# A decoder layer on eight cores: loads moved between queues, warm-ups cut, causal products merged, products reordered

### What does this kernel compute?

```python
# q, k: 32 maps of size 8; v: 16 heads of size 16
attn = softmax(scaling * q @ k.T + causal)
attn = attn[:, :, 0] - lam * attn[:, :, 1]
out = rms_norm(attn @ v) * g * (1.0 - LAMBDA_INIT)
x = layernorm(x + out @ Wo.T)
# cross attention: the map is 256 x 256, over feature channels
attention = softmax((ctx @ Wq.T + bq) @ (ctx @ Wk.T + bk).T)
x = layernorm(x + einsum('bln,bmn->blm', x, attention))
x = layernorm(x + (silu(x @ w_gate.T) * (x @ w_up.T)) @ w_down.T)
```

### Which lines change?

The keys are loaded from ScalarE's queue at the start, and the second query and key weights from the same queue once the queries are there. The context is issued right behind the queries, without a wait. The up and down weights are issued once the maxima of all four quads have been added. There are 7 warm-up products instead of 10. The causal mask of a head is one product over 64 partitions instead of two over 32. On TensorE the context's products stand ahead of the first scores, the energies ahead of the second projections, and the second transposition of maxima ahead of the pair it followed. VectorE adds the second maxima one head earlier. The first four gate blocks are computed with the first half of `u_tr` ahead of the second output projection, and with the other half behind `tokens_mixed`.

```diff
-WARM_UP = 10
+WARM_UP = 7
...
-        steps = sb("steps", [P, 4, P], BF16)
+        steps = sb("steps", [P, 2, P], BF16)
...
-        key_steps, query_steps = steps[:, 0:2], steps[:, 2:4]
+        key_steps, query_steps = steps[:, 0], steps[:, 1]
...
             load(queries[:], queries_in, "queries")
-            load(keys[:], keys_in, "keys")
+            load(context[:], context_in, "context")
             sp.wait_ge(loaded["queries"], 16)
-            load(context[:], context_in, "context")
-            load(second[:], second_in, "second")
             load(values[:], values_in, "values")
...
             load(wg_sb[:], wgT, "wg")
+            sp.wait_ge(m_added, QUADS)
             load(wu_sb[:], wuT, "wu")
             load(wd_sb[:], wdT, "wd")
...
         def _(act):
+            act.dma_start(keys[:], keys_in).then_inc(loaded["keys"], 16)
             nc.scalar.activation(first_exp[:], nc.const_aps.tensor(0.0, [P, 1], F32), ACT.Exp)
...
             act.wait_ge(loaded["queries"], 16)
+            act.dma_start(second[:], second_in).then_inc(loaded["second"], 16)
...
-            def causal_steps(head, part):
+            def causal_steps(head, rows):
                 r = head % 4
-                return add(t_bank[:, r].rearrange("p (s k) -> p s k", s=4)[:, 0:4:2], key_steps[tile(r), part],
-                           query_steps[tile(r), part].unsqueeze(1).to_broadcast([TILE, 2, P]), stop=(part == 1))
+                return add(t_bank[:, r].rearrange("p (s k) -> p s k", s=4)[:, 0:4:2], key_steps[rows],
+                           query_steps[rows].unsqueeze(1).to_broadcast([HALF, 2, P]), stop=True)
...
-                for part in range(2):
-                    causal_steps(c, part)
-                    mm = causal_steps(c + 1, part)
-                mm.then_inc(st_ready, 1)
+                causal_steps(c, slice(0, HALF))
+                causal_steps(c + 1, slice(HALF, P)).then_inc(st_ready, 1)
...
+            def hidden_part(w, bank, f, e):
+                return add(bank[:, blk(f % 4)], w[:, e, blk(f)], u_tr[:, e], start=(f % 4 == 0 and e == 0), stop=(e == EB - 1))
...
             project_keys(0)
-            scores(0)
             project_context(0)
             project_context(1)
+            scores(0)
+            energy()
             project_queries(1)
             project_keys(1)
-            energy()
             scores(1)
             maxima_transposed(0)
             project_values(0)
             project_values(1)
+            maxima_transposed(1)
             both(4, 0, 1)
-            maxima_transposed(1)
...
             heads_mixed(1)
+            pe.wait_ge(loaded["wg"], 16)
+            pe.wait_ge(uT0_out, 1)
+            for f in range(4):
+                hidden_part(wg_sb, gate_banks[0], f, 0)
             output_projection(1)
-            pe.wait_ge(uT0_out, 1)
-            pe.wait_ge(uT1_out, 1)
-            pe.wait_ge(loaded["wg"], 16)
-            hidden(wg_sb, gate_banks[0], range(2))
             tokens_mixed()
-            hidden(wg_sb, gate_banks[0], range(2, 4)).then_inc(gate_ready, 1)
+            for f in range(4):
+                mm = hidden_part(wg_sb, gate_banks[0], f, 1)
+            mm.then_inc(gate_ready, 1)
...
-            for head in range(6, 9):
-                score_max(head)
+            score_max(6)
+            score_max(7)
             add_maxima(1)
+            score_max(8)
             score_max(9)
```

More of the change, by code:

```diff
@@ L518, in transposed @@
                 for head in heads:
[L519 to L523, removed]
+                    if head % 2 == 0:
+                        causal_steps(head, slice(0, HALF))
+                    else:
+                        causal_steps(head, slice(HALF, P)).then_inc(st_ready, 1)
             def maxima_transposed(quad):
@@ L612, in hidden @@
                     for e in range(EB):
-                        mm = add(bank[:, blk(f % 4)], w[:, e, blk(f)], u_tr[:, e], start=(f % 4 == 0 and e == 0), stop=(e == EB - 1))
+                        mm = hidden_part(w, bank, f, e)
                 return mm
@@ L883, in causal @@
         later = np.tile(np.where(i[None, :] < i[:, None] + 1, MASKED, 0.0), (1, 2))
-        steps = [np.tile(a[TILE * n:TILE * n + TILE], (4, 1)) for a in (key, later) for n in range(2)]
+        steps = [np.tile(a, (2, 1)) for a in (key, later)]
         return bf16_bits(np.concatenate([np.zeros((P, P)), unseen], 1)), bf16_bits(np.concatenate(steps, 1))
```

### Where does the old version spend its time?

One profiled execution on the slowest core, in us unless ns is written; L12 is line 12 of the kernel. 1 busy time (PEld: TensorE's weight loads), 2 busy tenths in 40 slices (PEclk: granted clock), 3 DMA queues, 4 the chain that ended last, 5 costly groups with the idle time before them and its releaser, 6 DMA issues.

```text
span 51.2 us, 1116 instructions; the slowest of 8 cores (49.1 to 51.2 us)
## 1 busy us (share of the span) xinstructions
PE 42.5 (83%) x402; PEld 31.6 (62%) x402; DVE 27.7 (54%) x126; ACT 16.1 (31%) x36; POOL 20.9 (41%) x37
## 2 busy tenths in 40 slices
PE   4999944999999598898996999979999999995000
PEld 2334731985875566674563498847999999882000
DVE  0001580974897889916388498206462699703230
ACT  4703120171019565969029131722000290000000
POOL 3971065039999794049408707700024000000500
PEclk9999999999999999999999999999999999999975
DMA  0381399218979899995100000000000000000002
GB/s 0 55 324 49 64 269 359 76 21 216 347 186 331 282 301 301 320 397 250 51 0 0 0 0 0 0 0 0 13 0 0 0 0 0 0 0 0 0 4 98
DMA packets 1876, 5.52 MB, mean 108 GB/s; under 512 B 208, under 2 KB 720, under 8 KB 1488
## 3 DMA queue, kind: packets, MB, share of 16 engines
q1 hardware_dynamic: 1872, 5.46, 34.6%
HBM read 5.33 MB, written 0.13 MB: 107 GB/s over the span
## 4 chain that ended last, share of the span: by engine, by line
PE 63%; DMA 16%; DVE 6%; ACT 5%; issue 3%; POOLq 1%; POOL 0%
PE t_bank L382 38%; PE s_bank L382 21%; DMA context<-context_in 8%; DMA queries<-queries_in 7%; ACT prob L322 5%; PE s_bank L555 2%; DVE masked L714 2%; POOLq L46 1%; DVE x L856 1%; DVE stats L853 1%; DVE q_m L723 1%; PE s_bank L534 1%; PE t_bank L534 1%; ACT o_tr L344 1%; DVE maxima L714 1%
## 5 line engine op out<-in xcount | busy, mean ns | idle before, releaser
L714 DVE CUSTOM_DVE_ANT_0 masked<-s_bank,context 128x128 bf16<-128x128 f32 (+1 forms) x32 | 9.5, 354 | 2.2 <-DMA context<-context_in 1.3
L322 ACT ACTIVATE prob<-t_bank 128x768 f32<-128x768 f32 x8 | 6.2, 810 | 4.5 <-PE t_bank L382 4.5
L382 PE MATMUL s_bank<-k_m,q_m 32*128 32x128 f32 (+1 forms) x64 | 5.5, 344 | 1.6 <-DVE k_m L703 0.7
L223 POOL TENSOR_SCALAR q_m<-q_raw,keys 128x128 f32<-128x128 f32 x6 | 4.7, 785 | 4.4 <-ACT q_raw L290 4.4
L233 POOL TENSOR_TENSOR rms<-ss,half_power 128x4 f32<-128x4 f32 x4 | 4.1, 1018 | 4.1 <-DVE ss L749 4.1
L382 PE MATMUL t_bank<-q_m,k_m 32*128 32x256 f32 (+1 forms) x64 | 5.4, 347 | 0.2 <-ACT prob L322 0.2
L382 PEld LDWEIGHTS s_bank<-k_m,q_m 32*128 32x128 f32 x64 | 3.2, 185 | 3.2 <-issue 1.1
L627 PE MATMUL s_bank<-const-bfloat16-1.0 128*128 128x512 bf16 x10 | 4.4, 625 | 0.8 <-PEq L927 0.8
L382 PEld LDWEIGHTS t_bank<-q_m,k_m 32*128 32x128 f32 x64 | 4.2, 184 | 0.7 <-DVE q_m L723 0.4
L382 PE MATMUL s_bank<-prob,v_sb 128*32 128x256 f32 (+1 forms) x64 | 3.8, 333 | 0.7 <-ACT prob L322 0.4
L279 POOL TENSOR_TENSOR var<-mv,eps 128x1 f32<-128x1 f32 x1 | 0.2, 189 | 8.6 <-DVE mv L854 8.6
(11 more groups left out here) (115 smaller groups left out, 84.2 us busy)
## 6 DMA issues: line engine op xcount, KB each, us to landing
wg_sb<-wgT SPq DMA_DIRECT2D x1, 1024.0 KB, 8.4
wu_sb<-wuT SPq DMA_DIRECT2D x1, 1024.0 KB, 12.7
wd_sb<-wdT SPq DMA_DIRECT2D x1, 1024.0 KB, 14.6
queries<-queries_in SPq DMA_DIRECT2D x1, 384.0 KB, 3.7
context<-context_in SPq DMA_DIRECT2D x1, 320.0 KB, 4.3
second<-second_in SPq DMA_DIRECT2D x1, 256.0 KB, 4.6
values<-values_in SPq DMA_DIRECT2D x1, 256.0 KB, 4.8
wo_by_out<-woN SPq DMA_DIRECT2D x1, 256.0 KB, 4.0
```

The source lines that it names most:

```text
L223: nc.gpsimd.tensor_scalar(q_m[:, half, j, :, m], q_raw[:, half].rearrange("p (a t) -> p a t", a=TB), low, high, ALU.max, ALU.min).then_inc ...
L322: nc.scalar.activation(prob[:, quad, heads], t_bank[:, heads, 0:SEEN], ACT.Exp, scale=SCALING).then_inc(exp_done, 1)
L382: return nc.tensor.matmul(out_ap, lhsT, rhs, start=start, stop=stop, skip_group_check=True)
L714: ins = nc.vector.tensor_tensor_reduce(masked[:, r, cols], s_bank[:, r, cols], mask, 1.0, LOWEST, ALU.add, ALU.max, maxima[:, quad, late, ...
```

### What were the times without the change?

| what | value |
|---|---|
| median of 3 runs (lowest to highest) | 52.89 us (52.39 to 53.02) |
| profiled execution, its own time | 52.99 us |
| span of its slowest core (core 1), from first to last instruction | 51.2 us |
| spans of the eight cores | 49.1 to 51.2 us |
| TensorE matmul busy | 42.5 us, 83% of the span |
| TensorE weight load busy | 31.6 us, 62% |
| VectorE busy | 27.7 us, 54% |
| ScalarE busy | 16.1 us, 31% |
| GpSimd busy | 20.9 us, 41% |
| DMA share of the chain that ended last | 16% |

### Faster or slower?

The edit cost 5.6% of the run time.

| | before | after |
|---|---|---|
| time, median (lowest to highest) | 52.95 us (52.39 to 57.04) | 55.88 us (55.43 to 56.33) |
| profiled execution, its own time | 52.99 us | 55.82 us |
| span of its slowest core | 51.2 us (core 1) | 54.0 us (core 3) |
| spans of the eight cores | 49.1 to 51.2 us | 50.9 to 54.0 us |
| queries' landing, mean of the cores, latest core | 3.94, 4.43 us | 5.32, 6.23 us |

The kernel is slower: the ratio is 1.056, with a 95% interval from 1.043 to 1.070. A landing is the time of issue and the time to landing, added.

The account below looks back on a forecast made before the run. The prediction took arrivals, then a line of dependent work, to bound the slowest core's first third. Its terms, 1.1 + 0.7 - 0.5 + 0.1 - 0.2, gave 1.2 us; taking 1.1 off, it forecast 51.8 us, range 50.8 to 53.0.

Parts of the forecast that it names:

- the forecast gain: Whole kernel: 1.1 us taken off the time, giving 51.8 us.
- its sum of 1.2 us: All terms on the slowest core: 1.1 + 0.7 - 0.5 + 0.1 - 0.2 us; 1.1 us was taken off the time.
- a delay of the queries by the keys beside them: At the start: keys on a queue beside the queries may delay those slightly, so 1.1 instead of 1.2 us.
- 1.1 us of gain for the first reduction: VectorE's first score reduction should start near 7.8 us instead of 8.92, as queries' product and context come earlier.
- core 1's wait for the context, 1.33 us: On the slowest core VectorE waits 1.33 us for the context's masks before the first of its 32 score reductions.
- the strongest way to the other side: At the start: TensorE idles up to 0.7 us, 2.4 GHz comes late, 53.2 us; slower by over 2% had chance 0.07.
- the 0.73 us for which TensorE waited for masked keys: Before the first reduction: the context's products, arrived by 5.5 us, were to fit into this 0.73 us wait on TensorE.
- the energies earlier: Maxima of the energies, computed before the second projections, no longer leave VectorE idle: perhaps 0.7 us gained.
- the second transposition: On TensorE the second transposition of maxima now stands ahead of the next scores: about 0.5 us lost.
- merged causal products: Merging the causal mask's products saves 0.1 us on the path.
- the gates: Gates begun early lose the output projection's cover; TensorE waits for ScalarE's copy of u_tr: 0.2 us lost.

### Why was the prediction wrong?

The main cause: the loads that the change starts beside the queries' load make the queries land 1.4 us later in the mean (3.94 to 5.32 us, latest core 4.43 to 6.23 us), and with seven warm-ups TensorE sits idle over that and runs the first products at 1.2 GHz. The late landing eats the forecast gain, and the low clock makes the loss: in the kernel after, core 1 had its queries at 5.73 us, ran at 2.4 GHz and ended at 50.9 us, core 3 had them at 6.13 us, ran at 1.2 GHz and ended at 54.0 us. At 2.4 GHz core 3 would have ended near 51.2 us (an estimate: its start at 6.13 us, core 1's 3.49 us to the first reduction, and 41.6 us to the end), where the slowest core of before ended. With the moved loads and seven warm-ups alone put into the kernel before it took 55.87 to 56.97 us in four executions; the moved loads alone gave 54.16 us against 52.9, and in the kernel after the three warm-ups put back brought it from 55.88 to 54.73 us.

Point by point:

- The forecast let the queries' product begin at 4.56 us and the context arrive by 5.5 us, and took 0.1 us off its sum of 1.2 us for a delay of the queries by the keys beside them. This step failed, and it carried the sum: 1.1 us of gain for the first reduction. The delay was 1.4 us in the mean. The queries' landing was taken from the profile of before, where only queries and keys (536 KB) were in flight. After, 856 KB were, on two queues, and on the slowest core queries, keys and context landed at 6.13, 6.32 and 6.95 us, within a microsecond of each other: they were moved together, not one after the other. The first reduction came at 12.40 us instead of the forecast 7.8.
- A second fault lay beside it: the forecast took core 1's wait for the context, 1.33 us, as what binds the kernel. On the other seven cores of the kernel before, the first reduction waited for TensorE's scores, and one of these cores (core 4) ended at 51.1 us against 51.2 us on core 1. With the context alone issued earlier, nothing else changed, it landed 0.9 us sooner and the time stayed (52.73 us, ratio 1.001).
- The delay was not a plain sum. Moving only the keys delayed the queries by 0.7 us in the mean, freeing only the context, behind the keys on SyncE's queue, by 0.3 us, and neither changed the time; with both, and the context issued 0.5 us earlier, it was 1.5 us. The Trainium skill, "DMA: Bandwidth & Descriptors", section "Queues, rings and completion order", says that each DMA engine takes turns between the queues that have work for it, and that the increment of a semaphore lands only after every earlier write of that engine, across its queues. The trace agrees with the consequence: the keys' landing follows the queries' by 0.2 us on all eight cores of the kernel after, although the keys have less than half the bytes. Which of the two mechanisms sets the delay no run here tells apart.
- As the strongest way to the other side the forecast named that TensorE idles up to 0.7 us, the rise to 2.4 GHz comes late, and the time is 53.2 us. The mechanism was right, its size was not: the idle time was 0.6 to 2.4 us on the eight cores instead of up to 0.7, seven of them ran the keys' products at 1.2 GHz, and the slowest needed 6.27 us from its first product to the first reduction instead of 3.49. With seven warm-ups alone in the kernel before, where the idle time was at most 0.42 us, the kernel was even 0.6% faster, but for one of five executions, of 54.55 us. On the slowest core of the kernel after the warm-ups had ended 2.23 us before its first product. The Trainium skill, "TensorE: Matmul & The Clock Gate", section "What's actually happening", says that the throttled clock is the default state and activity releases it. The traces agree on the first half: on all eight cores of the kernel after the seven warm-ups, TensorE's first work, ran 0.42 us apart, which is 1.2 GHz. They do not show the second as a rule, since after the same seven warm-ups core 1 ran at 2.4 GHz behind 1.88 us of idle time and core 5 at 1.2 GHz behind 1.97 us. The page also puts the penalty of the ramp under 1% of a typical kernel's span; here three warm-ups more or fewer made 2.1% (55.88 against 54.73 us), and the measurement decides for this kernel.
- The context's products were to fit into the 0.73 us for which TensorE waited for masked keys, and the context's wait of 1.33 us was to go away. Right: on core 1 after, the only core at 2.4 GHz, the first reduction came 3.49 us behind the first queries' product, against 3.94 us on core 1 before. But on core 3 of before, where the context was in time, it was already 3.31 us.
- The further terms were the energies earlier (0.7 us gained), the second transposition (0.5 lost), merged causal products (0.1 gained) and the gates (0.2 lost), together 0.1 us gained. The sum came out: from the first reduction to the end it is 41.6 us on every core after, and 41.4 to 42.3 us before with a median of 41.7, so 0.1 us of gain in the median core. The gates' wait was 0.24 us, forecast as 0.2; the other three were not measured one by one, so their agreement in the sum may be luck.

What stays open is the sign of that rest of the change together with late queries. With ten warm-ups, the kernel after took 54.73 us and the kernel before with the moved loads 54.16; with seven it was 55.88 against 56.79 us. The two differences go different ways, and each time is that of the one core that starts worst. Open is also why, after the same instructions at the same times, one core ran at 2.4 GHz and another at 1.2: with ten warm-ups in the kernel after, two cores began their queries' product at 5.80 and 5.77 us and ended at 50.9 and 53.0 us. No run tried more than ten warm-ups, or the rest of the change with the loads left as they were.

### What carries over to other kernels?

The landing of the load that everything waits on has to be read together with what else is in flight: a later transfer that is wanted sooner is worth starting early only if the first one's landing does not move, and the cheap test is to change one load alone and read the landings on all cores. It is not enough alone, as here two changes that each left the time unchanged did harm together. A wait of the slowest core is worth no more than its distance to the next core that does not have it. More warm-ups shorten the idle time before the first data, and here they left fewer cores at the low clock (one of eight with ten, seven with seven, in the kernel after); cut them only after the landing is settled, not in the same step as a change of the loads. Where the time is that of the slowest of eight cores, read the start of all eight, since the median core may look well.

### What did the runs show of the hardware?

Two changes of loads that each left the time unchanged (1.002 and 1.001) cost 2.1% together with the second weights' load on ScalarE's queue, and 8% (a ratio from one execution) when the warm-ups were cut as well. The ten warm-ups had hidden the first signs: on most cores they last until 4.98 us, and a queries' landing ahead of that delays no product there.

Late data and a low clock are separate costs. With the moved loads and ten warm-ups, the core with the latest queries (6.63 us) ended at 52.2 us at 2.4 GHz, and one with queries at 6.03 us ended at 54.1 us at 1.2 GHz.

The granted clock in the profile's rows did not show the slow start. In these rows of core 3 of the kernel after, a table by stretches, it stands as 1.00 (the number behind POOL's busy time, before the DMA share) from 6.1 to 10.7 us, where products run at half speed:

```profile
3.90:6.10 2.20, 0.01 (x1) 0.00 (x0) 0.00 (x0) 0.00 (x0) 0.00 (x0) 1.00 0.64 222
6.10:10.70 4.60, 4.57 (x13) 3.38 (x14) 2.07 (x9) 0.79 (x3) 1.76 (x3) 1.00 0.50 137
```

The first row is the idle stretch: one product's tail, while the DMA engines are busy 64% of the time at 222 GB/s. That the clock was 1.2 GHz in most of the second is read from the distance of products of a known shape (0.43 us instead of 0.22 us for 128x256). It is not always so: on core 0 of the kernel before with the moved loads and seven warm-ups the same number stood at 0.60 from 6.1 to 10.7 us and 0.64 from there to 15.0 us, and the context's products, begun at 10.08 us, took 2.08 us instead of 1.13 us.
